# M h and h^T g as seven block products each, in an attention block with split fp32 operands

**Trace summary.** The page is one execution under the profiler, slowest core; times in us unless marked ns, Lnnn a source line. Parts: engine busy times, 40 slices in busy tenths (PEclk is TensorE's granted clock), DMA queues, the critical chain, the costliest instruction groups (busy, mean ns, idle before and its releaser), DMA issues.

```text
span 2152.9 us, 25851 instructions
## 1 busy us (share of the span) xinstructions
PE 2137.9 (99%) x9440; PEld 1766.7 (82%) x9440; DVE 1295.6 (60%) x1622; ACT 776.2 (36%) x1177; POOL 589.9 (27%) x544
## 2 busy tenths in 40 slices
PE   8999999999999999999999999999999999999998
PEld 7888888888888888888888888888888888888887
DVE  4556575554756547565465754657555475655656
ACT  4341434423343242333413344143442333334242
POOL 2231332303223032231323323133230322303222
PEclk8999999999999999999999999999999999999999
DMA  5003020030300303002030110302003030030201
GB/s 196 1 1 118 1 91 26 0 117 0 113 4 0 117 0 117 0 19 97 0 117 0 56 61 0 117 0 95 22 0 117 0 117 0 0 117 0 78 1 40
DMA packets 44744, 105.19 MB, mean 49 GB/s; under 512 B 1713, under 2 KB 1713, under 8 KB 44721
## 3 DMA queue, kind: packets, MB, share of 16 engines
q1 hardware_dynamic: 44592, 104.86, 13.6%
q0 software_dynamic: 128, 0.01, 0.0%
HBM read 71.32 MB, written 33.55 MB: 49 GB/s over the span
## 4 chain that ended last, share of the span: by engine, by line
PE 95%; DVE 3%; issue 1%; ACT 1%; POOL 0%; DMA 0%; POOLq 0%; ACTq 0%
PE ps L250 32%; PE ps L251 31%; PE ps L252 31%; DVE pt_lo L572 1%; DVE st L568 1%; DVE g_lo L546 0%; DVE v_lo L553 0%; ACT xs L237 0%; ACT h_hi L240 0%; PE ps L350 0%; DMA wraw<-in_qkv_w 0%; ACT v_hi L496 0%; DVE pv_lo L305 0%; PE ps L203 0%; PE ps L182 0%
## 5 line engine op out<-in xcount | busy, mean ns | idle before, releaser
L250 PE MATMUL ps<-g_hi,h_hi 128*128 128x512 f32 x1024 | 402.8, 393 | 1.9 <-DVE g_lo L546 1.8
L250 PE MATMUL ps<-pt_hi,v_hi 128*128 128x512 f32 x1024 | 398.5, 389 | 1.7 <-DVE pt_lo L572 1.7
L251 PE MATMUL ps<-g_lo,h_hi 128*128 128x512 f32 x1024 | 398.8, 389 | 0.0
L252 PE MATMUL ps<-g_hi,h_lo 128*128 128x512 f32 x1024 | 398.6, 389 | 0.0
L251 PE MATMUL ps<-pt_lo,v_hi 128*128 128x512 f32 x1024 | 398.3, 389 | 0.0
L252 PE MATMUL ps<-pt_hi,v_lo 128*128 128x512 f32 x1024 | 398.3, 389 | 0.0
L503 ACT ACTIVATE st<-ps 128x512 f32<-128x512 f32 x256 | 153.3, 599 | 557.3 <-PE ps L252 557.3
L662 POOL TENSOR_TENSOR esum<-esum,st 128x512 f32<-128x512 f32 x192 | 316.8, 1650 | 27.8 <-ACT st L507 12.6
L563 DVE TENSOR_TENSOR rmax<-rmax,st 128x512 f32<-128x512 f32 x192 | 133.0, 693 | 317.0 <-ACT st L503 317.0
L572 DVE TENSOR_TENSOR pt_lo<-st,pt_hi 128x512 fp32r<-128x512 f32 x256 | 284.5, 1116 | 57.2 <-ACT pt_hi L513 57.1
L568 DVE TENSOR_TENSOR st<-st,cmax 128x512 f32<-128x512 f32 x256 | 236.8, 935 | 125.4 <-POOL cmax L653 125.4
(11 more groups left out here) (76 smaller groups left out, 2796.6 us busy)
## 6 DMA issues: line engine op xcount, KB each, us to landing
xs<-in_x SPq DMA_DIRECT2D x16, 2048.0 KB, 10.7
res<-in_x SPq DMA_DIRECT2D x32, 1024.0 KB, 5.0
out<-res SPq DMA_DIRECT2D x31, 1024.0 KB, 4.2
wraw<-in_qkv_w SPq DMA_DIRECT2D x12, 256.0 KB, 5.3
wraw<-in_projT SPq DMA_DIRECT2D x4, 256.0 KB, 11.4
out<-res SPq DMA_DIRECT2D x4, 256.0 KB, 2.1
gnw<-in_gn_w POOLq DMA_DIRECT2D x1, 2.0 KB, 4.0
gnb<-in_gn_b POOLq DMA_DIRECT2D x1, 2.0 KB, 4.0
```

What stands on the lines that cost most here:

```text
L250: nc.tensor.matmul(ps[:, bank, :], lh, rh, start=first, stop=False)
L251: nc.tensor.matmul(ps[:, bank, :], lh, rl, start=False, stop=False)
L252: return nc.tensor.matmul(ps[:, bank, :], ll, rh, start=False, stop=last)
```

**Starting point.**

- time: 2155.22 us median of 3 (2152.8 to 2156.28)
- profiled execution: 2154.64 us, span 2152.9 us
- TensorE matmul busy: 2137.9 us, 99%, 9440 instructions
- VectorE busy: 1295.6 us, 60%, 1622 instructions
- ScalarE busy: 776.2 us, 36%
- GpSimd busy: 589.9 us, 27%
- DMA: 105.19 MB, mean 49 GB/s
- chain that ended last: PE 95%, DVE 3%, issue 1%, ACT 1%
- ScalarE copy PSUM to st, 128x512: 599 ns mean of 256
- matmul 128x128 by 128x512: 389 to 393 ns from start to end

**Reference program.**

```python
B, C, H, W = (16, 512, 32, 32); GROUPS = 32; N = H * W
h = group_norm(x, gn_w, gn_b)                    # 16 channels per group
qkv = einsum('bchw,oc->bohw', h, qkv_w) + qkv_b
q, k, v = split(qkv)                             # each (B, N, C)
attn = softmax(einsum('bnc,bmc->bnm', q, k) * C ** -0.5, axis=-1)
h = einsum('bnm,bmc->bnc', attn, v)
h = einsum('bchw,oc->bohw', h, proj_w) + proj_b
return x + h
```

**Change tried.** M h and h^T g are computed by Strassen's scheme in Winograd's form. M, h and g are cut in 2x2 blocks, with seven combinations kept of each; g takes 84 matmuls and the scores 168, so a batch has 540. The products of one output tile are chained through PSUM: a bank is seeded with a copy of another (ScalarE), products are added into it, and VectorE adds what can't be accumulated. v and the outputs keep their form, but all of g, then all scores, then all of v, then the outputs are computed. VectorE now makes the sums of blocks and their lo parts and the running sums of the exponentials; ScalarE copies the outputs out of PSUM, and GpSimd scales them and adds the residual during the next batch. The operands of M and of PV lie in one place in SBUF, and are reloaded from DRAM each batch.

The core of the diff, added lines alone:

```diff
+    G_ORDER = [(0, P1), (0, P5), (0, P6), (0, P2), (1, P1), (1, P5), (0, P4), (1, P6), (0, P3), (1, P2),
+               (0, P7), (1, P4), (1, P3), (1, P7)]
...
+    GH_ORDER = [(0, P1), (0, P7), (0, P6), (0, P2), (0, P4), (1, P1), (0, P3), (0, P5),
+                (1, P7), (1, P2), (1, P6), (1, P4), (1, P3), (1, P5)]
...
+    S_ORDER = [(0, P1), (0, P7), (0, P2), (1, P1), (0, P6), (1, P2), (1, P7), (1, P6), (0, P5), (1, P5),
+               (0, P4), (1, P4), (0, P3), (1, P3)]
+    SN = 2 * len(S_ORDER)
...
+    H_ORDER = [P1, P5, P2, P6, P4, P7, P3]
...
+        def h_sums(dve, b):
+            dve.wait_ge(h_full, at(b, CT, CT))
+            nc.vector.tensor_tensor(hsum, A21, A22, ALU.add).then_inc(h_sum, 1)
+            dve.wait_ge(h_sum, at(b, 4, 1))
+            nc.vector.tensor_tensor(A21, A11, A21, ALU.subtract).then_inc(h_sum, 1)
+        def h_s2(dve, b):
+            dve.wait_ge(h_lod, at(b, HN, H_AT[P5]))
+            nc.vector.tensor_tensor(hsum, hsum, A11, ALU.subtract).then_inc(h_sum, 1)
+        def h_s4(dve, b):
+            dve.wait_ge(h_sum, at(b, 4, 3))
+            dve.wait_ge(h_lod, at(b, HN, H_AT[P4]))
+            nc.vector.tensor_tensor(A22, A12, hsum, ALU.subtract).then_inc(h_sum, 1)
...
+        def h_act(act, b):
+            for p in H_ORDER:
+                h_hi_half(act, b, p)
...
+        def h_dve(dve, b):
+            h_sums(dve, b)
+            h_lo_half(dve, b, P1)
+            h_lo_half(dve, b, P5)
+            h_s2(dve, b)
+            if isinstance(b, int) and b == 0:
+                output_offset(dve)
+            h_lo_half(dve, b, P2)
+            h_lo_half(dve, b, P6)
+            h_lo_half(dve, b, P4)
+            h_s4(dve, b)
+            h_lo_half(dve, b, P7)
+            h_lo_half(dve, b, P3)
...
+            def g_product(s, p):
+                if s == 0:
+                    pe.wait_ge(h_lod, at(b, HN, H_AT[p]))
+                if (s, p) == G_ORDER[0]:
+                    if not first:
+                        pe.wait_ge(wm_in, at(b, 32, 0))
+                if p == P1 and not first:
+                    pe.wait_ge(o_ev, at(b, 2 * CT, 4 * s + 1 - 2 * CT))
+                if p == P5 and s == 0 and first:
+                    pe.wait_ge(vec_out, 3)
+                if p == P5 and not first:
+                    pe.wait_ge(o_ev, at(b, 2 * CT, 4 * s + 3 - 2 * CT))
+                if p in (P6, P2):
+                    pe.wait_ge(g_seed, at(b, 4, 2 * s + 1))
+                if p == P4:
+                    pe.wait_ge(g_u4, at(b, 2, s + 1))
+                if p in (P3, P7):
+                    pe.wait_ge(g_seed, at(b, 4, 2 * s + 2))
+                what = {P1: "a", P2: "a", P6: "u", P3: "u", P5: "r", P4: "r", P7: "y"}[p]
+                js = slice(s * P, (s + 1) * P)
+                for t in range(2):
+                    mm = product(g_bank(s, what), (wm_hi[:, p, t, js], wm_lo[:, p, t, js]),
+                                 (h_hi[:, p, t, :], h_lo[:, p, t, :]), p in (P1, P5) and t == 0,
+                                 t == 1, seeded=True)
+                mm.then_inc(g_mm, 1)
...
+            def s_product(r, i, p):
+                s = 2 * r + i
+                if r == 0:
+                    pe.wait_ge(g_lod, at(b, 14, max(GH_AT[0, p], GH_AT[1, p])))
+                if p == P1:
+                    if r == 0:
+                        pe.wait_ge(g_lod, at(b, 14, GH_AT[i, P6]))
+                    else:
+                        pe.wait_ge(s_ev, at(b, 8, i + 1))
+                if p == P7:
+                    if r == 0:
+                        pe.wait_ge(g_sum, at(b, 6, GSUM_AT[i, P5]))
+                        pe.wait_ge(g_lod, at(b, 14, GH_AT[i, P3]))
+                    else:
+                        pe.wait_ge(s_out7, at(b, 4, i + 1))
+                if p == P2:
+                    pe.wait_ge(s_seed, at(b, 8, 4 * r + i + 1))
+                if p == P5:
+                    pe.wait_ge(s_seed, at(b, 8, 4 * r + 2 + i + 1))
+                if p == P3:
+                    pe.wait_ge(s_add, at(b, 8, 4 * r + i + 1))
+                what = {P1: "a", P2: "a", P6: "u", P5: "u", P3: "u", P4: "y", P7: "e"}[p]
+                ms = slice(s * P, (s + 1) * P)
+                for t in range(2):
+                    mm = product(s_bank(i, what), (h_hi[:, p, t, ms], h_lo[:, p, t, ms]),
+                                 (g_hi[:, p, t, :], g_lo[:, p, t, :]), p in (P1, P7) and t == 0,
+                                 t == 1, seeded=True)
+                mm.then_inc(s_mm, 1)
...
             def v_tile(m):
...
+                left, right = ((P1, P2), (0, 2)) if m < 4 else ((P5, P4), (0, 4))
+                for k in range(2):
+                    for t in range(2):
+                        mm = product(V_BANKS[m], (h_hi[:, left[k], t, ms], h_lo[:, left[k], t, ms]),
+                                     (pv_hi[:, right[k] + t, :], pv_lo[:, right[k] + t, :]),
+                                     k == 0 and t == 0, k == 1 and t == 1)
+                mm.then_inc(v_mm, 1)
...
+            def outputs(ch):
                 for m in range(NT):
+                    if nxt is not None and ch == 0 and m == 4:
+                        pe.wait_ge(v_lod, at(b, NT, 5))
+                        group_mean_mm(pe, nxt, STAT_BANK)
+                    if nxt is not None and ch == 0 and m == 6:
+                        group_var_mm(pe, nxt, STAT_BANK)
+                    if nxt is not None and ch == 1 and m == 0:
+                        pe.wait_ge(stat, at(nxt, STATS, STATS - 1))
+                    pe.wait_ge(p_lod, at(b, 2 * Q, ch * Q + m // 2 + 1))
+                    if ch == 0:
+                        pe.wait_ge(v_lod, at(b, NT, max(m + 1, 4)))
                     for j in range(CT):
                         js = slice(j * P, (j + 1) * P)
...
+            for s, p in G_ORDER:
+                g_product(s, p)
+            for r in range(2):
+                for i, p in S_ORDER:
+                    s_product(r, i, p)
...
+            def g_seed_u(s):
+                act.wait_ge(g_mm, at(b, GN, G_AT[s, P1]))
+                if before is not None:
+                    act.wait_ge(o_ev, at(b, 2 * CT, 4 * s + 2 - 2 * CT))
+                nc.scalar.activation(ps[:, g_bank(s, "u"), :], ps[:, g_bank(s, "a"), :],
+                                     ACT.Copy).then_inc(g_seed, 1)
...
+            def residual(ch, j):
+                if ch == 0:
+                    act.wait_ge(res0_in, at(b, 16, 0))
+                else:
+                    act.wait_ge(res1_in[j], at(b, 16, 0))
+                nc.scalar.activation(res[:, j, :], res[:, j, :], ACT.Identity,
+                                     bias=obias[:, j:j + 1]).then_inc(res_b, 1)
...
+            def raw_out(ch, j):
+                act.wait_ge(o_mm, at(b, 2 * NT, (ch + 1) * NT))
+                if ch == 0 and before is not None:
+                    act.wait_ge(stored[0], at(b, 16, 0))
+                if ch == 1:
+                    act.wait_ge(h_lod, at(nxt, HN, HN))
+                nc.scalar.activation(ob_tile(ch, j), ps[:, 4 * ch + j, :], ACT.Copy).then_inc(o_ev, 1)
...
+            s_seed_y(1, 1)
+            if before is not None:
+                for j in range(CT):
+                    residual(1, j)
+            s_c12(1, 0)
+            s_c12(1, 1)
+            for m in range(Q):
+                v_hi_half(m)
                 exponentials(0, m)
+                p_hi_half(0, m)
+            for m in range(Q, NT):
+                v_hi_half(m)
+            exponentials(1, 0)
...
+            p_hi_half(1, 2)
+            if nxt is not None:
+                for j in range(CT):
+                    normalize(act, nxt, j)
+            p_hi_half(1, 3)
+            if nxt is not None:
+                for j in range(CT):
+                    raw_out(0, j)
+                act.wait_ge(v_mm, at(b, NT, NT))
+                h_act(act, nxt)
+                for j in range(CT):
+                    raw_out(1, j)
...
+            def inverted(ch):
+                dve.wait_ge(sum_all, at(b, 2, ch + 1 - 2))
+                nc.vector.reciprocal(tot[:, ch, :], tot[:, ch, :]).then_inc(inverse, 1)
...
+            if before is not None:
+                inverted(0)
+                inverted(1)
+            g_u4_sum(0)
...
+            running_max(0, 7)
+            running_max(1, 7)
+            running_max(1, 2)
+            running_max(1, 3)
+            shift(0, 0)
+            shift(0, 1)
             v_lo_half(0)
+            running_sum(0, 0)
+            p_lo_half(0, 0)
+            shift(0, 2)
+            v_lo_half(1)
+            running_sum(0, 1)
+            p_lo_half(0, 1)
+            shift(0, 3)
+            v_lo_half(2)
+            running_sum(0, 2)
+            p_lo_half(0, 2)
+            v_lo_half(3)
+            running_sum(0, 3)
+            p_lo_half(0, 3)
+            for m in range(Q, NT):
                 if nxt is not None:
+                    channel_stats(dve, nxt, 2 * (m - Q))
```

(191 more changed lines are left out.)

698 lines of the change are left out of this document (387 added, 311 removed).

**Forecast.** The prediction took TensorE to bound the kernel. Per batch, 9 to 10 us of stalls against 8.2 us gained, plus about 10 us of set-up, were to give 2170 us, range 2080 to 2235 us.

**Effect.** Slower: a run takes 5.2% more time than it did.

The kernel after takes 2265.98 us (median of 4; 2263.83 to 2267.86) against 2154.76 us for the kernel before in the same comparison: a ratio of 1.0516, 95% interval 1.0498 to 1.0535. It is slower, as forecast, but by 111 us and not by 15, and outside the range of 2080 to 2235 us.

The account below looks back on a forecast made before the run.

Parts of the forecast that it names:

- 9 to 10 us of stalls per batch: TensorE waits at the first outputs, and at g and the first scores, together 9 to 10 us per batch.
- the 8.2 us gained: On TensorE's path, 36 large matmuls fewer per batch at 0.227 us each: 8.2 us, or 131 us over 16 batches.
- 10 us of set-up: The longer set-up adds about 10 us to the launch.
- the wait in g: At the start of g, the first seed comes about 1.4 us late, behind output copies that wait for the next h.
- the wait at the outputs: From the scores' end to the first outputs, GpSimd and VectorE need 27 us against 22 us of v products: about 5 us stall.
- The combinations of g: Between g and the scores, they trail the first score products by about 3 us.
- The reloads of both operands: Reloads from DRAM each batch have tens of microseconds each and cost nothing.
- strongest way to the other side: GpSimd and VectorE have just enough slack, nearly all 131 us kept: about 2040 us; chance of faster by over 0.2% 0.37.

**Why the prediction had the direction and missed the size.**

**The main cause.** The change does remove 36 of 576 matmuls per batch, and they are worth what the prediction put on them: 8.2 us, 131 us in all. It lost more than that because TensorE, which had hardly waited before, now waits twice per batch, 3.9 us at the third product of g and 5.8 us at the first output product, and after each of these idle stretches its clock is granted at half for some 10 matmuls. The runs show it: with only the residual tiles moved 3 to 5 us earlier the kernel took 2184.25 us for 2265.98, with only the first seed and one reciprocal moved 2202.39 us, and with both 2114.51 us, 1.8% less than the 2154.33 us of the kernel before. The seven products for eight pay once the two waits are shortened; the waits, with the low clock behind them, made the change slower.

**The step that failed: the clock was left out.** The prediction set 9 to 10 us of stalls per batch against the 8.2 us gained, added 10 us of set-up, and forecast 2170 us. It counted stalls as idle time only. In the trace 6 to 14 matmuls behind the wait in g and 6 to 11 behind the wait at the outputs start 0.427 us apart and not 0.227 us, at a granted clock of 0.50, the lower level of 1.2 GHz; this costs 4.1 us per batch in the mean, 62 us in all. With TensorE given unused matmuls in both waits, 16 and 24, the clock stayed at the upper level, the real products were as late as ever, and the kernel took 2206.73 us. That is 59 us less, of the 96 us that the prediction missed by. The Trainium skill, in "TensorE: Matmul & The Clock Gate", Part 1 on the clock gate, says that the array is at 1.2 GHz after it has been idle and gets 2.4 GHz back after sustained work; the trace agrees, with 0.50 granted behind the two long waits and 1.00 in the v products between them. By that page the waits had a second price, and it was there to be read.

**The wait at the outputs: right, with its size.** The prediction put it at about 5 us: GpSimd free 4 us after the scores, 8.6 us for the reduction, 14 us of VectorE. In the trace GpSimd is free 4.0 us after the scores, the maximum is out 8.1 us later, VectorE takes 15.1 us, and the wait costs 5.8 us. The two shifts beside a second reduction took 3.23 us where two of 1.22 us had been put in. With the residual tiles earlier TensorE idled 1.4 us there and not 5.6. In the first batch, which has no earlier output tiles to finish, it was 2.6 us in the kernel after.

**The wait in g: right place, too small.** The prediction had the first seed of g late by 1.4 us, behind the copies of the last outputs, which wait for the next h; it was 3.9, or 38 us more over the launch. What was mis-sized is the chain that makes the next h. GpSimd's fifteen small operations for the normalization took 8.6 us (1119.8 to 1128.4), where the same ones took 4.6 us in a batch of the kernel before. They now run beside VectorE's sums and subtractions:

```profile
1119.81 0.57 POOL L270 TENSOR_TENSOR newt<-rstd 128x4 f32<-128x4 f32 x1 [13.95 <-DVE rstd L263]
1120.45 0.65 POOL L272 TENSOR_TENSOR newt<-newt,vhalf 128x4 f32<-128x4 f32 x1
1121.18 1.26 POOL L274 TENSOR_TENSOR newt<-c,newt 128x4 f32<-128x4 f32 x1
...
1126.77 0.20 POOL L272 TENSOR_TENSOR newt<-newt,vhalf 128x4 f32<-128x4 f32 x1
```

and the four normalizations, the last hi part of the exponentials and all of h come after them. VectorE sat idle for 7.67 us in front of its last lo part of the exponentials, which the prediction had it work through. The first block sum of h then took 3.27 us beside GpSimd's sum over partitions, where the next operation, right behind that sum, took 1.23 us (the last row is GpSimd's sum):

```profile
1134.03 1.23 DVE L912 TENSOR_TENSOR pt_lo<-st,pt_hi 128x1024 fp32r<-128x1024 f32 x1 [7.67 <-ACT pt_hi L732]
1135.17 3.27 DVE L306 TENSOR_TENSOR res<-xs_a,xs_b 128x1024 f32<-128x1024 f32 x1
1138.47 1.23 DVE L308 TENSOR_TENSOR xs_a<-xs_a 128x1024 f32<-128x1024 f32 x1
...
1134.29 4.08 POOL L1050 PARTITION_ALL_REDUCE tot<-acc  x1 [5.92 <-issue]
```

That these slow rows share the time with the other engine is shown; that sharing is the reason, and that these rows are what lengthened the wait, was not tried by a run. The Trainium skill, in "SBUF — State Buffer", section "SBUF: two separate sides", says that a GpSimd operation that reads SBUF and a VectorE operation with two SBUF inputs hold one pair of ports in turn, each blocking the other; the rows above go with it, and so do five steps of the running maximum, which took 7.07 us during GpSimd's output tiles and 3.86 us with those tiles out of the way.

**Two terms that were too large.** The combinations of g were to trail the first score products by 3 us; the two waits there cost 1.2 us. The longer set-up was to cost 10 us; the first product of g started at 41.9 us, for 42.6 us before. These two errors, some 27 and 11 us, covered part of the others. The forecast was also below its own sum: stalls of 5, 1.4 and 3 us less the 8.2 us gained, over 15 or 16 batches, and 10 us of set-up give about 2183 us and not 2170. Set side by side, the miss of 96 us is 62 us of low clock, 38 us in g and 11 us at the outputs, less 38 us of terms that were too large, and 13 us of that slip; about 10 us stay unexplained.

**What was right to leave out.** The reloads of both operands cost TensorE nothing that shows: the v products run at 101 instructions in 22.5 us with a DMA share of 0.38, the full pace, and no wait of weight lies among those released by a DMA. No run without the reloads was made, so this rests on the trace. That VectorE's load bounds a batch is refuted by the run with both moves: VectorE as busy as in the kernel after, a period of 128.2 us for 138.5. The prediction's own strongest way to the other side was that GpSimd and VectorE have just enough slack, for about 2040 us. In the order of the change they had not, by 9.7 us of waits per batch, and even with both moves the kernel took 2114.51 us.

**What to carry to other kernels.**

When a change takes work from a TensorE that never waits, look for the two or three places where the helpers' chain now ends last, and price each as the idle time plus the matmuls that follow at the low clock; here that second part was 4.1 us beside 9.7. Look at several batches for this price, since one batch may not be typical. Work off the path can sit on it by its place in an engine's order: a residual tile prepared some 5 us too late on ScalarE held up GpSimd, then the maximum, then VectorE, then TensorE. Before such a change is given up, try to move the operation that releases each wait; here two reorderings turned 5% slower into 1.8% faster.

**What the hardware showed that was not expected.**

- TensorE idle for 3.7 to 3.9 or for 5.4 to 5.8 us came back at half clock each of 30 times in the kernel after, for 6 to 14 matmuls. The idle time does not set the number: behind 3.74 us it was 6 in one batch and 14 in another. What sets it is not shown.
- Idle for 1.2 to 1.7 us, 60 times in the three runs with the moves, it came back at full clock.
- In between lie the waits of 2.4 to 2.6 us at outputs of the first and the last batch, ten in the five kernels with the change. In seven of them a group of matmuls followed at half clock, in three at once and in four only behind three to five matmuls at nearly the full pace; in three there was none. In the kernel after, behind 2.55 us of idle time:

```profile
131.20 0.47 PE L348 MATMUL ps<-pt_hi,v_hi 128*128 128x512 f32 x1 [2.55 <-DVE v_lo L917]
131.51 0.39 PE L349 MATMUL ps<-pt_lo,v_hi 128*128 128x512 f32 x1
131.74 0.48 PE L350 MATMUL ps<-pt_hi,v_lo 128*128 128x512 f32 x1
132.01 0.63 PE L348 MATMUL ps<-pt_hi,v_hi 128*128 128x512 f32 x1
132.44 0.63 PE L349 MATMUL ps<-pt_lo,v_hi 128*128 128x512 f32 x1
```

- Matmuls without use kept the clock at 1.00: 40 more per batch and a kernel 59 us faster.
- GpSimd operations on 4 elements per partition took 0.20 us, and up to 1.26 us beside VectorE's additions and subtractions.
